# Twelve layers in one launch: the weights of six layers, and the first context tiles, loaded during the layer ahead

### What is the reference?

```python
def _layernorm(x, axis=-1, eps=1e-05):
    m = jnp.mean(x, axis=axis, keepdims=True)
    v = jnp.var(x, axis=axis, keepdims=True)
    return (x - m) / jnp.sqrt(v + eps)
...
    x = x + _L0_xattn_ref(_layernorm(x), fside, ctx, ctx, ...)   # attention over 256 + 4096 keys
    x = x + _L0_attn_ref(_layernorm(x), ...)                     # causal attention with linear biases
    x = x + _L0_ffn_ref(_layernorm(x), ...)                      # routed experts
    x = x + _L1_xattn_ref(_layernorm(x), ctx, ctx, ...)          # attention over 4096 keys
    x = x + _L1_attn_ref(_layernorm(x), ...)                     # causal attention, two kinds of scores
    x = x + _L1_ffn_ref(_layernorm(x), ...)
    x = x + _L2_xattn_ref(_layernorm(x), ctx, ...)               # needs 256 rows of ctx (causal mask)
    x = x + _L2_attn_ref(_layernorm(x), ...)                     # state space, scan over tokens
    x = x + _L2_ffn_ref(_layernorm(x), ...)                      # experts choose tokens
    x = x + _L3_xattn_ref(_layernorm(x), ctx, ...)               # pooled attention over tokens and ctx
    x = x + _L3_attn_ref(_layernorm(x), ...)                     # complex attention
    x = x + _L3_ffn_ref(_layernorm(x), ...)                      # attention and grouped experts
    return x
```

### Which lines change?

Six weight tiles and three context tiles (of L1_xattn and L3_xattn: the turned context of the first batch element; of L2_xattn: its 512 context rows) are allocated once, at byte addresses given by hand at the end of SBUF. Their loads are issued by SyncE alone, with a semaphore that lives through the whole kernel: for L0_attn and L1_attn in the output projection of the layer ahead, for L1_xattn, L2_xattn and L3_xattn in the `normalize` of the feed-forward layer ahead, for L3_attn in the softmax stage of L3_xattn, but for its first 1024 columns, which are issued in its own `normalize`. The loading stages are gone; SyncE waits for the loads inside the layer's `normalize`. The clears of L1_attn and the cast of L0_attn run on GpSimd in that `normalize`. The loads of the rows of the context in L3_xattn, and of the second batch element in L1_xattn, are issued there as well.

```diff
-def normalize(nc, K, X, xn, xnT, eps, rms=False, w=None, fill=True):
+def normalize(nc, K, X, xn, xnT, eps, rms=False, w=None, fill=True, begin=(), late=(), await_loads=False, pool_engine=(), cast=None):
...
+            @block.sync
+            def _(sp):
+                K["weight_loads"].start(sp, begin)
+                K["sp_loads"].start(sp, late)
+                if await_loads:
+                    K["weight_loads"].wait(sp)
+
+            @block.gpsimd
+            def _(gp):
+                step = Steps(gp, pool_step)
+                for one in pool_engine:
+                    step(one())
+                if cast:
+                    K["weight_loads"].wait(gp)
+                    step(cast())
...
-def gemms(nc, K, jobs, ring=4, loads=(), vector=(), scalar=(), await_loads=None):
+def gemms(nc, K, jobs, ring=4, loads=(), vector=(), scalar=(), await_loads=None, begin=()):
...
             def _(sp):
+                K["weight_loads"].start(sp, begin)
                 load_ahead(sp, loads, loaded)
...
-        w = Weights(nc, p, "L0_attn", arrays, specs)
-        normalize(nc, K, X, xn, xnT, 1e-5)
-        with stage(nc, "cast") as (block, cast):
-            @block.gpsimd
-            def _(gp):
-                nc.gpsimd.tensor_copy(lines[:], w["lines"]).then_inc(cast, 1)
-                gp.wait_ge(cast, 1)
+        w = K["ahead"]["L0_attn"]
+        normalize(nc, K, X, xn, xnT, 1e-5, await_loads=True, cast=lambda: nc.gpsimd.tensor_copy(lines[:], w["lines"]))
...
-                load(nc, w.loads + context_loads(0))
-                normalize(nc, K, X, xn, xnT, 1e-5)
-                project_context(nc, K, w, list(zip(q_terms, q_at)), cxT, context_loads(1), keys_at, scrv,
+                cxT = [K["ahead"]["L1_context"], p1.sb("cxT1", [P, KC, S])]
+                normalize(nc, K, X, xn, xnT, 1e-5, await_loads=True, late=turned_context(arrays, cxT[1], 1))
+                project_context(nc, K, w, list(zip(q_terms, q_at)), cxT, keys_at, scrv,
...
-        add_to_residual(nc, K, X, w["o"], attT, 4, w["bo"])
+        add_to_residual(nc, K, X, w["o"], attT, 4, w["bo"], begin=K["begin"]["L0_attn" if raw else "L1_attn"])
...
-        w = Weights(nc, p, "L2_xattn", arrays, specs,
-                    [(side[:, t, :], arrays["ctx"][t // TB, (t % TB) * P:(t % TB + 1) * P, :]) for t in range(NT)])
-        normalize(nc, K, X, xn, xnT, 1e-5)
+        w = K["ahead"]["L2_xattn"]
+        normalize(nc, K, X, xn, xnT, 1e-5, await_loads=True)
...
-        w = Weights(nc, p, "L3_attn", arrays, specs)
+        w = K["ahead"]["L3_attn"]
...
-        normalize(nc, K, X, xn, xnT, 1e-5)
+        normalize(nc, K, X, xn, xnT, 1e-5, begin=w.first_loads, await_loads=True)
...
-            load(nc, w.loads, pool_engine=[lambda n=n: nc.gpsimd.memset(rows[n][:], 0.0) for n in NAMES])
-            normalize(nc, K, X, xn, xnT, 1e-5)
+            normalize(nc, K, X, xn, xnT, 1e-5, await_loads=True, pool_engine=[lambda n=n: nc.gpsimd.memset(rows[n][:], 0.0) for n in NAMES])
...
-            w = Weights(nc, p1, "L3_xattn", arrays, specs, late=(K["sp_loads"], turned_loads(0) + context_loads(0)))
+            w = K["ahead"]["L3_xattn"]
...
-            normalize(nc, K, X, xn, xnT, 1e-5)
+            normalize(nc, K, X, xn, xnT, 1e-5, await_loads=True, late=context_loads(0))
...
                 for dst, src in turned_loads:
                     sp.dma_start(dst, src).then_inc(turned_loaded, 16)
+                K["weight_loads"].start(sp, begin)
...
+    tiles = {"L0_attn": weights("L0_attn", 198.75), "L1_xattn": weights("L1_xattn", 179.5), "L1_attn": weights("L1_attn", 206.5),
+             "L2_xattn": weights("L2_xattn", 197.25), "L3_xattn": weights("L3_xattn", 183.5), "L3_attn": weights("L3_attn", 163.5, 1024),
+             "L1_context": Top(nc, 191.75).sb("L1_context", [P, KC, S]), "L2_side": Top(nc, 193.25).sb("L2_side", [P, NT, C]),
+             "L3_context": Top(nc, 191.75).sb("L3_context", [P, KC, S])}
```

More of the change, by code:

```diff
@@ L91, in __call__, with __init__, sb @@
         self.engine.wait_ge(self.done, self.n)
+class Top:
+    def __init__(self, nc, at):
+        self.nc, self.at = nc, int(at * 1024)
+    def sb(self, name, shape, dt=F32):
+        tile = self.nc.alloc_sbuf_tensor_at(name, shape, dt, offset=self.at)
+        self.at += int(np.prod(shape[1:])) * 4
+        return tile
 class Pool:
@@ L166, in normalize @@
         psI = p.ps("psI", [P, 512])
-        with stage(nc, "dve_step", "var_ready", "sd_ready", "rows_ready", "turned", "stored") as \
-                (block, dve_step, var_ready, sd_ready, rows_ready, turned, stored):
+        with stage(nc, "dve_step", "var_ready", "sd_ready", "rows_ready", "turned", "stored", "pool_step") as \
+                (block, dve_step, var_ready, sd_ready, rows_ready, turned, stored, pool_step):
+            @block.sync
[12 more added lines that the diff above has]
+                    step(cast())
             @block.vector
@@ L1043, with __init__ @@
 class Weights:
-    def __init__(self, nc, p, name, arrays, specs, also=(), vector=None, pool_engine=None, now=True, late=None):
+    def __init__(self, nc, p, name, arrays, specs, also=(), vector=None, pool_engine=None, now=True, late=None, later=0):
         self.specs = specs[name]
@@ L1049, in __init__ @@
         self.tile = p.sb(name + "_weights", [P, n])
-        cut = [n * i // 4 for i in range(5)]
+        cut = [later + (n - later) * i // 4 for i in range(5)]
         self.loads = [(self.tile[:, a:b], arrays[name][:, a:b]) for a, b in zip(cut, cut[1:]) if b > a]
+        self.first_loads = [(self.tile[:, 0:later], arrays[name][:, 0:later])] if later else []
         if now:
@@ L1062, in __getitem__, with add_to_residual @@
         return view
-def add_to_residual(nc, K, X, W, attT, kc, bias):
+def add_to_residual(nc, K, X, W, attT, kc, bias, begin=()):
     gemms(nc, K, project_rows(W, C, attT, lambda t: vadd(nc, X[:, t, :], X[:, t, :]), "v",
-                           bias=bias, kc=kc, ones=K["ones"][0:1, :]))
+                           bias=bias, kc=kc, ones=K["ones"][0:1, :]), begin=begin)
 def heads_T(nc, W, bias, xT, dst, kc=KC, extra=None):
@@ L1109, in turn_all, with project_context @@
              evac(k, t0), engine) for t0 in range(0, tiles, 4) for k in range(width // P)]
-def project_context(nc, K, w, q_jobs, cxT, loads, keys_at, scrv, clears, early, follow):
+def project_context(nc, K, w, q_jobs, cxT, keys_at, scrv, clears, early, follow):
     KRING, VRING, KSLOTS, VSLOTS = 4, 3, 5, 2
@@ L1125, in project_context @@
         rows = p.sb("rows", [P, VSLOTS, 4, H, 32])
-        with stage(nc, "padded", "context_loaded", "key_product", "value_product", "first_ready", "rest_ready", "second_ready", "third_ready",
+        with stage(nc, "padded", "key_product", "value_product", "first_ready", "rest_ready", "second_ready", "third_ready",
                    "added", *[f"keys_stored{i}" for i in range(KSLOTS)], *[f"values_stored{i}" for i in range(VSLOTS)]) as \
-                (block, padded, context_loaded, key_product, value_product, first_ready, rest_ready, second_ready, third_ready, added, *stored):
+                (block, padded, key_product, value_product, first_ready, rest_ready, second_ready, third_ready, added, *stored):
             keys_stored, values_stored = stored[:KSLOTS], stored[KSLOTS:]
@@ L1166, in _ @@
                     if b and n == 0:
-                        pe.wait_ge(context_loaded, 16 * len(loads))
+                        K["sp_loads"].wait(pe)
                     for m in range(KC):
@@ L1234, in store_keys @@
                     sp.dma_start(dst, parts[:, n % KSLOTS, :, :]).then_inc(keys_stored[n % KSLOTS], 16)
-                for dst, src in loads:
-                    sp.dma_start(dst, src).then_inc(context_loaded, 16)
                 for m in range(KC):
@@ L1249, in _ @@
                     sp.wait_ge(values_stored[i], 64 * len(range(i, len(steps), VSLOTS)))
-                sp.wait_ge(context_loaded, 16 * len(loads))
 def cross_attention(nc, K, X, arrays, specs, own, ahead, name):
@@ L1267, in cross_attention @@
     with pool(nc, name) as p:
-        w = Weights(nc, p, name, arrays, specs, now=False)
+        w = Weights(nc, p, name, arrays, specs, now=False) if raw else K["ahead"][name]
         attT = p.sb("attT", [P, 4, NTOK])
@@ L1307, in cross_attention @@
             else:
-                cxT = [p1.sb(f"cxT{b}", [P, KC, S]) for b in range(B)]
-                def context_loads(b):
-                    return [(cxT[b][:, k, n:n + S // 2], arrays["ctxT"][b, k * P:(k + 1) * P, n:n + S // 2]) for n in (0, S // 2) for k in range(KC)]
-                load(nc, w.loads + context_loads(0))
-                normalize(nc, K, X, xn, xnT, 1e-5)
-                project_context(nc, K, w, list(zip(q_terms, q_at)), cxT, context_loads(1), keys_at, scrv,
+                cxT = [K["ahead"]["L1_context"], p1.sb("cxT1", [P, KC, S])]
```

(40 more changed lines are left out.)

### What does the profiler show before the change?

How to read it: one execution, slowest core, us unless ns; L and a number is a source line. 1 busy time by engine, 2 the same in 40 slices (tenths; PEclk the granted TensorE clock), 3 DMA queues, 4 the chain that set the end, 5 groups by cost and what they waited for, 6 DMA issues and landing times. The chain is left out here.

```text
span 2727.5 us, 39094 instructions
## 1 busy us (share of the span) xinstructions
PE 2354.9 (86%) x15232; PEld 1369.2 (50%) x15232; DVE 1455.7 (53%) x2285; ACT 1055.4 (39%) x1896; POOL 381.9 (14%) x659
## 2 busy tenths in 40 slices
PE   3999999878999798999997786886889899798778
PEld 1344444435699463444443443352238557364547
DVE  4777777523222356888883685226976332223333
ACT  2566666612111233777774382124422132121310
POOL 2453000000000400000001250001630000000000
PEclk8899999988999897999999768887999999799789
DMA  7976544020353699555540001101014430200100
GB/s 193 235 187 160 117 92 63 14 94 3 139 216 155 224 281 239 115 96 122 101 59 34 12 1 47 41 1 64 0 51 144 162 124 1 97 1 24 78 0 8
DMA packets 108215, 258.62 MB, mean 95 GB/s; under 512 B 11808, under 2 KB 83072, under 8 KB 94080
## 3 DMA queue, kind: packets, MB, share of 16 engines
q1 hardware_dynamic: 101696, 203.71, 28.4%
q0 software_dynamic: 2736, 39.37, 4.3%
q10 hardware_dynamic: 3600, 13.04, 1.2%
HBM read 211.26 MB, written 44.83 MB: 94 GB/s over the span
## 5 line engine op out<-in xcount | busy, mean ns | idle before, releaser
L672 DVE TENSOR_REDUCE sta_parts<-sta_psA 128x1 f32<-128x1024 f32 x544 | 625.8, 1188 | 186.6 <-PE sta_psA L589 184.8
L730 ACT ACTIVATE sta_probs<-sta_psS 128x512 f32<-128x512 f32 x1056 | 575.8, 596 | 274.3 <-PE sta_psS L600 272.2
L600 PE MATMUL sta_psS<-L_xattn_qS,L_xattn_kst 99*128 99x256 bf16 x2112 | 355.9, 278 | 11.5 <-ACT sta_probs L730 6.6
L589 PE MATMUL sta_psA<-L_xattn_kst,L_xattn_qS 99*128 99x512 bf16 x1088 | 293.2, 387 | 45.7 <-PEq L59 30.8
L600 PEld LDWEIGHTS sta_psS<-L_xattn_qS,L_xattn_kst 99*128 99x128 bf16 x2112 | 161.2, 98 | 259.3 <-ACT sta_probs L730 183.4
L609 PE MATMUL sta_psO<-sta_probs,L_xattna_V 128*32 128x256 f32 x2560 | 189.5, 385 | 0.0
L589 PEld LDWEIGHTS sta_psA<-L_xattn_kst,L_xattn_qS 99*128 99x128 bf16 x1088 | 104.1, 99 | 130.4 <-DVE sta_parts L672 43.6
L204 ACT ACT_TABLE_LOAD x14 | 18.0, 1283 | 330.7 <-PEq L59 330.7
L609 PE MATMUL sta_psO<-sta_probs,L_xattn_V 128*32 128x256 f32 x1536 | 114.6, 389 | 0.0
L1014 ACT ACTIVATE sht_probs<-sht_psS 128x768 f32<-128x768 f32 (+1 forms) x64 | 55.3, 864 | 151.2 <-PE sht_psS L858 100.2
L449 POOL CAST sta_split<-sta_neg 128x2 bf16<-128x2 f32 x64 | 12.1, 190 | 716.1 <-issue 467.4
(11 more groups left out here) (629 smaller groups left out, 4018.6 us busy)
## 6 DMA issues: line engine op xcount, KB each, us to landing
L_xattn_kst<-L_xattn_keys SPq DMA_DIRECT2D x186, 136.0 KB, 5.0
L_xattn_kst<-L_xattn_keys SPq DMA_DIRECT2D x186, 128.0 KB, 4.7
L_xattn_values<-prj_rows SPq DMA_DIRECT2D x64, 256.0 KB, 3.8
L_xattn_keys<-prj_parts SPq DMA_DIRECT2D x32, 384.0 KB, 4.3
L_xattna_V<-in_ctxV SPq DMA_DIRECT2D x5, 2048.0 KB, 11.9
L_xattna_V<-L_xattn_values SPq DMA_DIRECT2D x5, 2048.0 KB, 11.4
l2f_W<-in_M SPq DMA_DIRECT2D x10, 1024.0 KB, 7.6
L_xattn_keys<-sta_bparts SPq DMA_DIRECT2D x24, 384.0 KB, 7.3
```

What stands on the lines that cost most here:

```text
L589: last = nc.tensor.matmul(psA[:, u % 2, col:col + rhs.shape[1]], lhsT, rhs, start=True, stop=True)
L600: last = nc.tensor.matmul(psS[:, at % 2, j * T:(j + 1) * T], lhsT, rhs, start=True, stop=True)
L672: nc.vector.tensor_reduce(into(parts[:, u // n % 2]), view(psA[:, u % 2, :]), AX.X, ALU.max).then_inc(max_taken, 1)
L730: nc.scalar.activation(probs[:, u % NP, i * 512:(i + 1) * 512], psS[:, at % 2, :], ACT.Exp, scale=scale).then_inc(probs_ready, 1)
```

### How fast was the old version?

| | |
|---|---|
| median of 3 runs | 2729.24 us (2728.44 to 2733.92) |
| profiled execution | 2729.31 us, span 2727.5 us |
| TensorE busy | 2354.9 us (86%) |
| VectorE busy | 1455.7 us (53%) |
| ScalarE busy | 1055.4 us (39%) |
| GpSimd busy | 381.9 us (14%) |
| mean granted TensorE clock | 0.913 of full speed |
| DMA | 258.62 MB, mean 95 GB/s |

### What happened to the run time?

Change in run time: -2.2%.

The kernel after the change takes 2669.03 us (median of 4 runs, 2668.71 to 2675.29); the kernel before, run beside it, takes 2731.58 us. The ratio is 0.9775, with a 95% interval of 0.9755 to 0.9796: faster by 2.0 to 2.5%. Medians count every run and ratios only those in the faster of the kernel's two states; of the experiments' runs one was slow, at 2752.42 us, with all loads in the layer's own normalization. The spans of the two profiled executions are 2727.5 and 2667.4 us, so the traces account for 60.1 us.

What follows compares the result with a forecast made beforehand. Where the change acts, it took the kernel as bound by loads with nothing beside them, not by an engine or a queue's total. Gains of 65.6 + 1 + 2 - 2, about 67 us, took 2729 to 2662 us, range 2651 to 2676 us.

Steps and rivals of the forecast that it cites:

- About 65.6 us of idle time go, with 0.6 us left at each boundary: VectorE's six waits at layer starts, 69.25 us together, vanish with the loading stages, less 0.6 us per stage change.
- every engine stands still in these gaps: At the six boundaries with a load, all engines idle until the loading stage ends, so all 69.25 us lie on the path.
- The two layers whose loads start only in the output projection just ahead don't wait: L0_attn and L1_attn: that projection plus the normalization outlast the idle times of 11.10 and 8.79 us, so no wait.
- L3_attn's last 1024 columns may show by up to 1 us: L3_attn still loads 1024 columns during its normalization; up to 1 us of that may show.
- The clears in L1_attn cost perhaps 1 us, by outlasting the normalization: GpSimd's four clears move from the load's shade into L1_attn's normalization and outlast it by perhaps 1 us.
- Some 2 us come back since TensorE starts warm: TensorE starts normalization matmuls cold after each wait; arriving sooner gives back some 2 us over six layers, an estimate.
- 1 us from the cast's stage: The separate stage for the cast in L0_attn goes too, saving an estimated 1 us.
- The context loads would delay the expert weights (the other side): 4 MB context loads delay L0_ffn, L2_ffn weights and next projections: over 70 us back, about 2735 us; slower by >0.2%: 0.03.

### Why was the prediction right in the main, and where it missed?

The prediction was 2662 us, in a range of 2651 to 2676 us, against a measured 2669.03 us: the range held it, and the direction was right. The sum forecast a gain of 67 us, and the traces show 60.1 us. The one large miss is the clears of L1_attn: put at 1 us, they came with 8.12 us more work there. The smaller misses nearly cancel (L2_attn took 3.10 us more, L0_xattn 1.95 us less, neither foreseen), which was luck. The main cause of the measured gain is that the loads of six layers start early enough to be hidden. The idle time of VectorE ahead of these layers fell from 69.25 us to 2.55 us. With the loads issued in each layer's own normalization, and no loading stage either, the kernel took 2716.93 us (0.9902 of the kernel before; the change has 0.9775); with early loads and a separate stage ahead of each of the six normalizations that waits for them, it took 2686.21 us in its one execution (0.981), and the six idle times were 9.21 us together. So the early start carries most of the gain, and dropping the stage little.

Point by point:

- **About 65.6 us of idle time go, with 0.6 us left at each boundary.** Right: 66.70 us went; 0.32 to 0.53 us are left. Only the reason, that every engine stands still in these gaps, was too broad: in L1_attn's gap GpSimd cleared for 7.23 us.
- **The two layers whose loads start only in the output projection just ahead don't wait.** Right. In L0_attn the DMA traffic of the load is over by about 553 us and the normalization starts at 555.85 us; in L1_attn it is over by about 1452 us, with the start at 1456.82 us.
- **L3_attn's last 1024 columns may show by up to 1 us.** Not seen as a wait: they land 4.1 us after their issue, and the products start 6.50 us after the layer's start, 6.61 us before the change. The layer is 1.09 us longer, about what TensorE's busy time grew by (132.52 to 133.58 us).
- **The clears in L1_attn cost perhaps 1 us, by outlasting the normalization.** This step failed. The layer's work grew by 8.12 us. The clears don't outlast the normalization (the last one ends at 1464.95 us, the normalization's last copy at 1467.00 us), they hold it: VectorE's four `tensor_scalar`, which read and write SBUF, took 5.60 us where they had taken 1.38 us. With the clears moved into the next stage alone, these instructions took 1.38 us again, and the layer, from start to start, 167.39 us instead of 177.16 us. Of those 9.8 us, 6.1 us are the earlier start of the products. The other 3.7 us come behind it, 3.3 us of them in the products' stage (21.78 us against 18.50 us), in which TensorE's granted clock fell from 1.00 to 0.50 for 6.7 us. All three kernels that clear in the normalization show this fall, and neither of the two others does; why the clock falls there, 9 to 10 us after the products began at full clock, stays open. The Trainium skill's page "SBUF — State Buffer", section "Who interferes with whom", says that VectorE and GpSimd share one pair of SBUF ports, that `tensor_scalar` can take it in its two-port mode, and that the one that comes second is then blocked for the whole instruction of the other. The traces agree: three of the four `tensor_scalar` took 1.50, 1.97 and 1.97 us and each ended 0.14 to 0.15 us after a clear; the fourth, behind the last clear, took 0.40 us, where 0.41 us is the median with the clears moved away.
- **Some 2 us come back since TensorE starts warm, and 1 us from the cast's stage.** Both were mis-sized. In L0_attn the work fell by 2.56 us. From the normalization's last copy to the first product it takes 0.86 us, where it took 2.90 us with the cast's stage between: that stage was worth 2.0 us. The other 0.5 us came from the normalization, in whose first 3 us TensorE was granted 1.00 instead of 0.50. With the same two clocks the products of L2_xattn start 0.68 us sooner in their layer. But L1_xattn and L3_xattn still began at 0.50 and 0.55, without any load to wait for, and their work changed by only 0.05 and 0.22 us; in L1_attn, at 1.00, the held instructions took up the gain.
- **The context loads would delay the expert weights (the other side).** Not seen: the work of L0_ffn was 218.63 us before and after, that of L2_ffn 123.50 and 123.67 us.

Not foreseen at all: L2_attn, which the change doesn't touch, took 3.10 us more. VectorE's busy time there is the same (146.55 and 146.54 us); TensorE's grew from 146.05 to 149.26 us, with a mean granted clock of 0.92 and 0.90. With the clears of L1_attn moved one stage on, the layer took, from start to start, 186.28 us at 0.90, and in the two kernels with the late loads and with the waiting stages 191.59 and 191.92 us at 0.85 (183.20 us before, 186.30 us after). In these five the layer's time goes with the clock; why the clock came out differently was not tested and stays open.

### What carries over to other kernels?

Read the idle time at each boundary between stages, not the share of busy time: TensorE was 86% busy, and 69 us lay in six gaps that TensorE and VectorE shared. Loads started in the layer ahead hid those gaps; dropping the stage without the early start saved less than half (0.9902 of the time before, against 0.9775). When work moves out of the shade of a wait, ask not only how long it lasts but what it holds where it lands: here the clears on GpSimd cost nothing beside VectorE's additions from PSUM (0.69 us each, as without them), and held its `tensor_scalar` from SBUF to SBUF.

### What did the runs show of the hardware?

- A held VectorE instruction counts as busy: four `tensor_scalar` of 128x256 took 1.38 us alone and 5.60 us beside GpSimd's clears of 128x2048. Even one of 128x4 took 0.66 us, and 1.88 us in the kernel with the waiting stages, where it takes 0.17 us alone. Not every instruction within SBUF is held: aggregated statistics (0.38 us for four) and a reciprocal (0.18 us) kept their times beside the clears, as did additions from PSUM (0.69 us).
- A wait costs TensorE twice: with loads started in L1_xattn's own normalization, the eight matmuls behind a wait of 11.7 us took 6.53 us, at a mean granted clock of 0.55, and 3.67 us at 1.00 without the wait. The page "TensorE: Matmul & The Clock Gate" of the Trainium skill, Part 1, names the two levels, 1.2 and 2.4 GHz; 6.53 to 3.67 is a ratio of 1.78.
